# One table set for exponential and logarithm on ScalarE, asked for by name

**Profile.** One profiled execution on the slowest core, in us unless ns is written; L12 is line 12 of the kernel. 1 busy time (PEld: TensorE's weight loads), 2 busy tenths in 40 slices (PEclk: granted clock), 3 DMA queues, 4 the chain that ended last, 5 costly groups with the idle time before them and its releaser, 6 DMA issues. The chain is left out here.

```text
span 2811.9 us, 28248 instructions
## 1 busy us (share of the span) xinstructions
PE 2493.0 (89%) x8396; PEld 1364.8 (49%) x8396; DVE 2261.3 (80%) x2250; ACT 1798.3 (64%) x3275; POOL 1748.2 (62%) x852
## 2 busy tenths in 40 slices
PE   5879799899989899898999979899899979999675
PEld 3534354454545355454544545454455535455233
DVE  4169597988979599897979869897987969799794
ACT  1364586867677576766758656675867658675552
POOL 0057485766758566685757558575766847576582
PEclk7879799999989899898999989899998979899887
DMA  3035243434434343453434345343434524253450
GB/s 124 0 109 126 64 118 92 131 77 126 117 85 121 87 113 84 117 121 82 120 95 121 75 115 125 82 120 90 126 74 120 122 68 122 72 137 89 114 127 16
DMA packets 160436, 282.92 MB, mean 101 GB/s; under 512 B 18113, under 2 KB 159105, under 8 KB 159506
## 3 DMA queue, kind: packets, MB, share of 16 engines
q1 hardware_dynamic: 151426, 271.78, 37.5%
q10 hardware_dynamic: 8848, 9.22, 1.1%
HBM read 271.71 MB, written 9.22 MB: 100 GB/s over the span
## 5 line engine op out<-in xcount | busy, mean ns | idle before, releaser
L561 POOL TENSOR_TENSOR work<-du,b_rows 128x1000 f32<-128x1000 f32 x512 | 1193.7, 2354 | 130.5 <-PE y_acc L827 69.5
L827 PE MATMUL y_acc<-work,ident 128*128 128x500 f32 x2048 | 999.7, 625 | 43.2 <-POOL work L573 23.8
L1011 DVE TENSOR_TENSOR_SCAN decay<-decay,work 128x1000 f32<-128x1000 f32 x384 | 855.2, 2234 | 60.1 <-ACT decay L649 31.9
L649 ACT ACTIVATE decay<-delta,neg_a 128x500 f32<-128x500 f32 x1024 | 647.7, 672 | 279.0 <-DVE work L1020 243.0
L827 PEld LDWEIGHTS y_acc<-work,ident 128*128 128x128 f32 x2048 | 399.5, 203 | 483.3 <-issue 406.2
L573 POOL TENSOR_TENSOR work<-work,c_rows 128x1000 f32<-128x1000 f32 x128 | 296.0, 2313 | 304.8 <-DVE work L1011 304.8
L1020 DVE TENSOR_TENSOR work<-decay,c_rows 128x1000 f32<-128x1000 f32 x384 | 455.9, 1194 | 6.2
L1011 DVE TENSOR_TENSOR_SCAN work<-decay,work 128x1000 f32<-128x1000 f32 x128 | 286.1, 2235 | 33.2 <-ACT decay L649 32.9
L702 ACT ACTIVATE region_pre<-ring,neg_max 125x125 f32<-125x125 f32 x256 | 89.6, 366 | 275.4 <-DVE neg_max L1150 238.2
L968 PE MATMUL ring<-region_pre,w_in 128*128 128x500 f32 x512 | 232.7, 599 | 31.2 <-ACT gate L754 30.5
L948 PE MATMUL ring<-h,w_f 128*128 128x500 f32 x512 | 232.3, 595 | 1.9 <-ACT h L726 0.7
(11 more groups left out here) (147 smaller groups left out, 2964.8 us busy)
## 6 DMA issues: line engine op xcount, KB each, us to landing
b_rows<-bc_scratch SPq DMA_DIRECT2D x512, 250.0 KB, 3.6
c_rows<-bc_scratch SPq DMA_DIRECT2D x512, 250.0 KB, 4.1
out<-h ACTq DMA_DIRECT2D x16, 500.0 KB
region_mlp<-in_f_nat SPq DMA_DIRECT2D x1, 1024.0 KB
work<-in_up SPq DMA_DIRECT2D x1, 1024.0 KB, 9.6
work<-in_down SPq DMA_DIRECT2D x1, 1024.0 KB, 11.7
region_pre<-in_f_t SPq DMA_DIRECT2D x1, 1024.0 KB, 12.2
w_f<-in_f SPq DMA_DIRECT2D x1, 1024.0 KB, 12.2
```

What stands on the lines that cost most here:

```text
L561: nc.gpsimd.tensor_tensor(work[:, f % W_SLOTS], du[:, HT * h:HT * h + HT, :], b_rows[:, f % B_SLOTS].unsqueeze(1).to_broadcast([P, HT, T]) ...
L649: ins_ = nc.scalar.activation(decay[:, f % DA_SLOTS, m * T:(m + 1) * T], delta[:, HT * h + m], ACT.Exp, scale=neg_a[:, HT * h + m, n:n + 1])
L827: ins_ = nc.tensor.matmul(y_acc[m][:, 0:T], ident[:, :], work[:, (past[s_term] + j) % W_SLOTS, m], start=(j % NS == 0), stop=last, skip_gr ...
L1011: nc.vector.tensor_tensor_scan(w if j in POOL_READS else a, a, w, 0.0, ALU.mult, ALU.add).then_inc(s_state, 1)
```

**Old kernel.**

- time, median of 3 runs: 2828.19 us (2817.54 to 2836.44)
- profiled execution, its own time: 2813.81 us
- its span: 2811.9 us
- TensorE (PE) busy: 2493.0 us, 89%
- VectorE (DVE) busy: 2261.3 us, 80%
- ScalarE (ACT) busy: 1798.3 us, 64%
- GpSimd (POOL) busy: 1748.2 us, 62%
- mean granted clock of TensorE: 0.909

**Task.**

```python
# attention
attn = jax.nn.softmax(scores, axis=-1)                      # exp
# selective scan (D_INNER 512, D_STATE 16)
u = jax.nn.silu(u)                                          # silu
delta = jax.nn.softplus(dt @ W_dt + b_dt)                   # exp, then log
deltaA = jnp.exp(jnp.einsum('bld,dn->bldn', delta, A))      # exp
...
h = dA * h + dbu
y = jnp.einsum('bdn,bn->bd', h, c)
...
y = y * jax.nn.silu(res)                                    # silu
# feed-forward
h = jax.nn.gelu(_ternary_linear(x, w_up), approximate=False) # gelu
```

**Modification.** A helper loads the set `natural_log_exp_and_others` by name unless the variable `table` says that the last function that needed a set of its own was already exp or log. It is called ahead of the decay, the softmax, `soft_exp` and `soft_log`. The gelu and silu stages only note that they have changed the set. `table` lives while the instructions of one run of steps are written down, and starts empty in each.

```diff
                 @block.scalar
                 def _(act):
+                    table = [None]
+
+                    def exp_and_log():
+                        if table[0] != "exp":
+                            nc.scalar.preload_act_table_set("natural_log_exp_and_others")
+                            table[0] = "exp"
+
...
                                 if (j - DA_SLOTS) % UNITS in VECTOR_READS:
                                     wait_read(act, past, j - DA_SLOTS)
+                            exp_and_log()
                             for m in range(HT):
...
                             src = bank(nth, "up", m)[:, 0:T]
+                            table[0] = "gelu"
                             nc.scalar.activation(g_parts[:, 0, m], src, ACT.Gelu)
...
+                            exp_and_log()
                             for q in range(4):
...
+                            table[0] = "silu"
                             nc.scalar.activation(gate[:, o, m], bank(nth, "w_in", KI + m)[:, 0:T],
                                                  ACT.Silu).then_inc(s_tile_act, 1)
...
                         def silu(m):
                             act.wait_ge(s_conv, past[s_conv] + m + 1)
+                            table[0] = "silu"
                             nc.scalar.activation(u[:, m], u[:, m], ACT.Silu).then_inc(s_u, 1)
...
+                            exp_and_log()
                             nc.scalar.activation(part, part, ACT.Exp, scale=-1.0).then_inc(s_soft, 1)
...
+                            exp_and_log()
                             nc.scalar.activation(part, part, ACT.Ln, bias=1.0).then_inc(s_log, 1)
```

**Effect.** The kernel needs nearly the same time, 0.49% less.

The changed kernel takes 2816.43 us (median of 17 runs, 2802.57 to 2829.47). The kernel before, run beside it, takes 2828.46 us (17 runs, 2817.54 to 2840.85). The ratio is 0.9951, with a 95% interval of 0.9932 to 0.9970. So it is faster by 0.5%, 12 us, clear of the noise and within 1%.

What follows compares the result with a forecast made beforehand. The prediction took TensorE (busy 89% of the span), not ScalarE (64%), to set the pace. Of 82 us of loads removed, 16 x 0.8 = 13 us would reach the end, giving 2814 us, range 2786 to 2836.

Steps and rivals of the forecast that it cites:

- the step that failed: At the end of each of 16 softplus steps: 0 to 1.8 us reach the end, likeliest 0.8, 13 us in all.
- The loads: In 16 softplus stages on ScalarE: all four table loads go, 64 of 218, 82 us of ScalarE's time.
- What is off the path: At a step's end: GpSimd's delta up to 3.85 us sooner, but VectorE's gating waits for TensorE's twelve sums; most gain becomes idle.
- The B rows: Behind the output store, issued after the second exponential: sent for 1.3 to 2.5 us sooner; GpSimd's first product ends that much sooner.
- The rival: Automatic loads stay beside named ones: five more a step, ScalarE 103 us more, 2870 us; chance of slower by over 1% 0.04.

**Why the prediction was right, and where it was not.**

The kernel works its 16 groups in a pipeline of steps, 16 of which have a softplus stage on ScalarE; the steps are written down in runs of two to four, and all engines meet at the end of a run. I measured each stage from the first matmul of w_dt, the projection that feeds softplus, to the next step's first scan. The main cause of the 12 us: 59 of 218 table loads are gone, 1.28 us each, but only those in six of the 16 softplus stages shorten the kernel. These are the first stage, which has no scan beside it, the four at the end of a run, and the last. With the loads put back in these six alone (20 loads) the kernel took 1.0007 times the time before (0.9990 to 1.0023): the whole gain was gone. With them put back in the ten others instead (40 loads) it took 0.9968 times the time before (0.9946 to 0.9989). That interval alone would also allow for a part of the gain, but in the trace the six stretches from w_dt to the scan sum to 192.9 us, as with all the loads gone (192.6; before 205.4).

- The time. Forecast 2814 us and 13 us of gain, within 2786 to 2836; measured 2816.43 us and 12.0 us. Both are near, but the way to them was not right, as the step that failed shows.
- The loads. I forecast 64 fewer, 82 us of ScalarE's time. There were 59 fewer: at the head of each of five executions of a run of steps one load by name stays, which I had named but not taken off the 64. ScalarE's busy time fell by 81.8 us all the same: 59 x 1.283 = 75.7, and nearly all the rest is overlap. Without a load between them two activations overlap by about 0.1 us and the overlap counts once; the durations added up fell by 76.0 us only.
- What is off the path. I said that VectorE follows TensorE at a step's end, so that most of the gain becomes idle time. It held: in the one stage that I compared closely, the seventh, GpSimd's delta started 2.7 us sooner against TensorE's sums, and VectorE's wait for those sums grew from 2.81 to 4.24 us. I had allowed GpSimd up to 3.85 us, three loads. One of the three only lengthened ScalarE's wait for the last w_dt product, from 0.26 to 1.69 us.
- The B rows, which GpSimd multiplies by and which are sent for once the output store has landed. I expected them 1.3 to 2.5 us sooner. In steps inside a run they were sent for 1.5 us sooner (17.2 instead of 18.7 us after the first w_dt matmul, where TensorE's clock was alike). That brought nothing there: with the output store moved ahead of softplus GpSimd's first product started another 4.4 us sooner, and the scan started as before, 25.1 to 25.3 us after w_dt, behind VectorE's wait of 4.80 us for the output projection on TensorE.
- The step that failed: "I expect 0 to 1.8 us a step to reach the end, likeliest 0.8: 16 x 0.8 = 13 us". I had read the end of one step and multiplied it by 16. Ten of the 16 gave nothing. The first gave 3.6 us, the four meetings 1.4, 2.0, 0.9 and 3.3, the last 1.7, together 12.8, less 1.06 for the load that now stands ahead of the first softmax. (These are single traces; a meeting's figure is good to about 1 us, for TensorE's clock changes it.) That the total came out near is luck: my guess of 0.8 rested on no reading and lay between the two kinds; by the stage that I had in hand it should have been 0 for the ten, and the six had to be read by themselves.
- The rival, that automatic loads would stay beside those by name (2870 us), did not come about. In the changed kernel gelu kept its 61 loads, silu its 16, and the lines of exp and log have none of their own.

Why the edges pay: at a meeting, no engine starts the next run before the last one has ended this one. Before, GpSimd's delta, du and memset ended last (966.46 us in one such step, behind the second logarithm). After, it was SyncE's wait for the output store (963.60), or at the first meeting, which has no store, still GpSimd. All of these are behind softplus, so loads that are hidden inside a run count there. The next patches were sent for 22.15 us after w_dt before and 19.40 after. In the first stage the scan waited 2.09 us for GpSimd's product, which comes straight behind the second logarithm; with three loads gone GpSimd was 4.1 us sooner and that wait was gone. In the last, the scan waits for GpSimd, GpSimd for the B rows, and these for the store behind the second exponential: with the store put ahead of softplus this stage fell from 23.14 to 19.10 us. Inside a run the same chain runs beside TensorE's sums and projections, which take 24.5 of the stretch's 25 us.

**What to carry to other kernels.**

Before a gain per step is multiplied by the number of steps, sort the steps: the first and the last of a pipeline, and those that end at a barrier, have other waits than the steady ones, and a side engine that is hidden in the steady steps can set the time there. Compare traces over a stretch between two events that both kernels have; whole spans here differed by more than the gain. What stands behind a long side chain only by its place in a list, like a store, is worth moving ahead of it. With the table loads gone and the store moved the kernel took 0.9901 of the time before (0.9872 to 0.9930, four runs), with the loads gone alone 0.9951 (0.9932 to 0.9970). Of the 14 us between, 4 are the store's at the last step and 0.8 to 1.3 at each of three meetings; the rest is not shown to be its doing.

**What the hardware showed.**

A switch of table set cost more than the row of the load says, but little more. In the steps inside a run the first logarithm of softplus ends 7.93 us after the first w_dt matmul with one load in front of it and 6.50 without, 1.43 us for a load of 1.283. Without the load the logarithm starts 0.14 us before the activation ahead has ended (in one step of the changed kernel at 1122.92 and 1123.06 us). With it, it starts when the load has ended (1126.14 and 1126.12 us in the same step before). The Trainium skill, page "ScalarE: Activation LUTs", section "What ACT_TABLE_LOAD costs", gives 1283 ns for the load and about 1380 ns more for a drain, 2.66 us in all. The first figure agrees with all 218 loads here, the total does not; the measurement decides. The section "Table sets: the hidden batching unit" of the same page says that exp and ln share the set natural_log_exp_and_others and need one load. The trace agrees where the set is asked for by name. The automatic placement took four loads for exp, log, exp, log, exp, although that set exists.
